# The first layer norm of a fused layer: ScalarE evicts the transposed tiles, VectorE scales all tiles first, and the last outputs are stored one by one

### What is the reference?

```python
xn  = layernorm(x)                        # 8 x 2048 x 1024, no gamma
# attention branch: a second layer norm, gamma and beta, then gated linear attention
xn2 = layernorm(xn) * gamma + beta
q, k, v = heads(xn2 @ Wq), heads(xn2 @ Wk), heads(xn2 @ Wv)
alpha = sigmoid(heads(xn2 @ Wa + ba));  k = k / max(norm(k), 1e-12)
S_t = alpha_t * S_(t-1) + k_t v_t^T;  o_t = S_t q_t          # scan over 2048 tokens
attn = o @ Wo + xn
# feed-forward branch, ternary weights (-1, 0, 1) with a scale per output
h = silu((xn @ w1.T) * w1_s) * ((xn @ w2.T) * w2_s)          # 1024 -> 4096: "U"
h = gelu((h @ h1.T) * h1_s)                                  # 4096 -> 4096
h = gelu((h @ h2.T) * h2_s)                                  # 4096 -> 4096
out = x + attn(xn) + (h @ w3.T) * w3_s                       # 4096 -> 1024
```

### What does the change do?

Four things are changed. In the first half's layer norm ScalarE copies the transposed tiles to xn (xn_back0) and signals it with ac_xe. VectorE does the statistics and scalings of all eight tiles before any gated product, and ScalarE's root for the second layer norm is taken for all tiles at once, behind one multiply of VectorE (ln_var2). GpSimd's loads of U's first three weight tiles wait for x's 2nd, 5th and 7th tile, and the load of the constants is issued behind x's 5th. TensorE's transposes of tiles 6 and 7 both stand ahead of the third unit. At the end of the second half, the last four outputs are stored one by one.

```diff
@@ -217,6 +217,9 @@
         pe_tx = sem("pe_tx")
         pe_t2 = sem("pe_t2")
         ve_xe = sem("ve_xe")
+        ac_xe = sem("ac_xe")
+        ac_r1 = sem("ac_r1")
+        ve_r1 = sem("ve_r1")
         ac_x2 = sem("ac_x2")
         u1_ld = sems("u1_ld", 3)
         u2_ld = sems("u2_ld", 3)
@@ -299,7 +302,9 @@
         ban, gam, bet, s1c, s2c, hs1c, hs2c, s3c = (col[name] for name, _ in CONSTS)
         S_bf = [sb(f"Sbf{p}", [128, 128], BF16) for p in range(NIC)]
         stats = [sb(f"stats{i}", [128, 12], F32) for i in range(3)]
-        mvcol = [sb(f"mvcol{i}", [128, 8], F32) for i in range(NT128)]
+
+        mvall = sb("mvall", [128, NT128 * 8], F32)
+        mvcol = [mvall[:, 8 * i:8 * i + 8] for i in range(NT128)]
         cc = sb("cc", [128, 2], F32)
         cend = [sb(f"cend{p}", [128, NCH], F32) for p in range(NIC)]
         ring_base = top
@@ -470,7 +475,7 @@
 
             for tt in range(NT128):
                 load_x(0, tt)
-                if tt == 1:
+                if tt == 4:
                     sp.dma_start(out=cv[:, :], in_=cv_d[:, :]).then_inc(vec_ld, 16)
             for h in range(2):
                 t0h = h * TH
@@ -526,9 +531,11 @@
                 load_res(1)
                 next_x(3)
                 for c in range(LAYER_PAIRS[2]):
-                    sp.wait_ge(ve_out, N_W * h + 4 * (c + 1))
-                    for q in range(4):
+
+                    one = h == 1 and c == LAYER_PAIRS[2] - 1
+                    for n, q in enumerate((0, 3, 1, 2)):
                         i = 4 * c + q
+                        sp.wait_ge(ve_out, N_W * h + 4 * c + (n + 1 if one else 4))
                         sp.dma_start(out=rows(out_d, c + LAYER_PAIRS[2] * (q // 2), q % 2),
                                      in_=res_t[i % 8][:, :]).then_inc(out_st[i % 8], 16)
                     if c < 2:
@@ -599,11 +606,11 @@
                                   fill=0.0, base=0, pattern=[[1, 128]], channel_multiplier=-1))
             done(gp.memset(e2[0:64, 0:64], 1.0))
             done(gp.memset(e2[64:128, 64:128], 1.0))
-            gp.wait_ge(x_ld[3], 16)
+            gp.wait_ge(x_ld[1], 16)
             load_u(0, 0)
-            gp.wait_ge(x_ld[5], 16)
+            gp.wait_ge(x_ld[4], 16)
             load_u(0, 1)
-            gp.wait_ge(x_ld[7], 16)
+            gp.wait_ge(x_ld[6], 16)
             load_u(0, 2)
 
             for h in range(2):
@@ -643,10 +650,10 @@
 
             def turn_xn(g):
                 pe.wait_ge(ve_sc, g + 1)
-                if g >= NT128:
-                    pe.wait_ge(ve_xe, g)
-                elif g >= 2:
-                    pe.wait_ge(ve_xe, g - 1)
+                if g > NT128:
+                    pe.wait_ge(ve_xe, g - NT128)
+                elif 2 <= g < NT128:
+                    pe.wait_ge(ac_xe, g - 1)
                 for dc in range(NDC):
                     op = pe.transpose(pT_xn[ln_bank(g)][:, dc * 128:(dc + 1) * 128],
                                       xn_tl(g)[:, dc * 128:(dc + 1) * 128], ident_b[:, :])
@@ -669,14 +676,14 @@
                 for tt in range(4):
                     turn_xn(tt)
 
-                pe.wait_ge(ve_xe, 4)
+                pe.wait_ge(ac_xe, 4)
                 gate_and_value(0, 0)
                 turn_xn(4)
                 turn_xn(5)
                 gate_and_value(0, 1)
                 turn_xn(6)
+                turn_xn(7)
                 gate_and_value(0, 2)
-                turn_xn(7)
 
 
             def turn(h, st, n):
@@ -956,9 +963,11 @@
             ln()
             pe.wait_ge(gp_const, 14)
             for h in range(2):
-                pe.wait_ge(ve_xe, NT128 * (h + 1))
                 if h:
+                    pe.wait_ge(ve_xe, NT128)
                     pe.wait_ge(ve_out, N_W * h - 4)
+                else:
+                    pe.wait_ge(ac_xe, NT128)
                 slots(h)
                 layers(h)
 
@@ -1001,6 +1010,12 @@
                 elif g >= NT128 + 2:
                     ve.wait_ge(pe_t2, g - 1)
                 ve.tensor_scalar(ln2_tl(g), xn_tl(g), mvcol[g % NT128][:, 7:8], None, ALU.mult).then_inc(ve_ln, 1)
+
+
+            def ln_var2():
+                mv = mvall[:, :].rearrange("q (t c) -> q c t", c=8)
+                ve.wait_ge(ac_r1, 1)
+                ve.tensor_tensor(mv[:, 5, :], mv[:, 1, :], mv[:, 4, :], ALU.mult).then_inc(ve_r1, 1)
 
             def xn_back(g):
                 ve.wait_ge(pe_tx, g + 1)
@@ -1081,15 +1096,21 @@
             def ln():
                 ln_stats(0)
                 ln_stats(1)
-                for tt in range(NT128):
-                    ln_scale(tt)
-                    if tt + 2 < NT128:
-                        ln_stats(tt + 2)
-                    xn_back(tt)
-                    if tt == NT128 - EARLY:
-                        ve.wait_ge(vec_ld, 16)
-                    if tt >= NT128 - EARLY:
-                        gated(0, tt - NT128 + EARLY)
+                ln_scale(0)
+                ln_stats(2)
+                ln_scale(1)
+                ln_stats(3)
+                ln_scale(2)
+                ln_scale(3)
+                for tt in range(4, NT128):
+                    ln_stats(tt)
+                    if tt > 4:
+                        ln_scale(tt - 1)
+                ln_scale(NT128 - 1)
+                ln_var2()
+                ve.wait_ge(vec_ld, 16)
+                for k in range(EARLY):
+                    gated(0, k)
 
 
             def ln_ahead(h, st, n):
@@ -1188,6 +1209,7 @@
                     if 0 <= j < N_W:
                         xt = xf_t[j % 8][:, :]
                         ve.wait_ge(xf_ld[j % 8], 16 * (2 * h + j // 8 + 1))
+                        ve.wait_ge(ac_xe, NT128)
                         ve.tensor_tensor(xt, xt, cols(xn, j // NTT, j % NTT), ALU.add).then_inc(ve_xf, 1)
 
                     for q in range(NPC - 1):
@@ -1354,6 +1376,18 @@
                                     scale=mv[:, 4:5]))
                 ac.activation(mv[:, 7:8], mv[:, 6:7], AF.Exp, scale=-0.5).then_inc(ac_r2, 1)
 
+
+
+            def ln_front0(g):
+                mv = mvcol[g]
+                ac.wait_ge(ve_st, g + 1)
+                chain(ac.activation(mv[:, 2:3], mv[:, 1:2], AF.Ln, bias=cc[:, 0:1]))
+                ac.activation(mv[:, 3:4], mv[:, 2:3], AF.Exp, scale=-0.5).then_inc(ac_rs, 1)
+
+            def xn_back0(g):
+                ac.wait_ge(pe_tx, g + 1)
+                ac.copy(tile_cols(xn, g), pT_xn[ln_bank(g)][:, :]).then_inc(ac_xe, 1)
+
             def xn2_back(g):
                 ac.wait_ge(pe_t2, g + 1)
                 for dc in range(NDC):
@@ -1406,11 +1440,29 @@
 
 
             def ln():
-                for tt in range(NT128):
-                    ln_front(tt)
+                mv = mvall[:, :].rearrange("q (t c) -> q c t", c=8)
+                ln_front0(0)
+                ln_front0(1)
+                xn_back0(0)
+                ln_front0(2)
+                xn_back0(1)
+                ln_front0(3)
+                xn_back0(2)
+                xn_back0(3)
+                for tt in range(4, NT128):
+                    ln_front0(tt)
+                xn_back0(4)
+                xn_back0(5)
+                ac.activation(mv[:, 4, :], mv[:, 2, :], AF.Exp, scale=-1.0).then_inc(ac_r1, 1)
+                ac.wait_ge(ve_r1, 1)
+                chain(ac.activation(mv[:, 6, :], mv[:, 5, :], AF.Ln, bias=cc[:, 0:1]))
+                ac.activation(mv[:, 7, :], mv[:, 6, :], AF.Exp, scale=-0.5).then_inc(ac_r2, NT128)
                 ac.wait_ge(vec_ld, 16)
-                for k in range(EARLY):
-                    silu(0, k)
+                silu(0, 0)
+                xn_back0(6)
+                silu(0, 1)
+                xn_back0(7)
+                silu(0, 2)
 
 
             def ln_ahead(h, st, n):
```

### What does the profiler show before the change?

How to read it: one execution, slowest core, us unless ns; L and a number is a source line. 1 busy time by engine, 2 the same in 40 slices (tenths; PEclk the granted TensorE clock), 3 DMA queues, 4 the chain that set the end, 5 groups by cost and what they waited for, 6 DMA issues and landing times.

```text
span 2393.8 us, 31577 instructions; the slowest of 8 cores (2390.2 to 2393.8 us)
## 1 busy us (share of the span) xinstructions
PE 2350.3 (98%) x11360; PEld 1076.3 (45%) x11360; DVE 954.5 (40%) x1321; ACT 663.1 (28%) x1098; POOL 239.1 (10%) x462
## 2 busy tenths in 40 slices
PE   6999999999999999999999999999999999999998
PEld 3444444444444444444444444444444444444443
DVE  5467842222243222227544777322222522222253
ACT  4787211111111111112326851111111111111110
POOL 1111100000000000000011111000000000000000
PEclk9999999999999999999999999999999999999999
DMA  7345965555554545557963469545455555555576
GB/s 145 56 75 87 155 138 88 88 89 88 87 88 85 88 85 89 86 90 143 192 116 61 74 105 166 115 80 91 85 89 88 89 88 88 89 88 88 86 133 133
DMA packets 84965, 239.11 MB, mean 100 GB/s; under 512 B 9424, under 2 KB 9552, under 8 KB 84304
## 3 DMA queue, kind: packets, MB, share of 16 engines
q0 software_dynamic: 63936, 195.06, 49.2%
q1 hardware_dynamic: 20880, 42.03, 7.2%
HBM read 415.32 MB, written 16.78 MB: 181 GB/s over the span
## 4 chain that ended last, share of the span: by engine, by line
PE 94%; DVE 2%; issue 1%; ACT 1%; DMA 1%; SPq 0%; DVEq 0%; ACTq 0%
PE pX L898 41%; PE pZ L898 20%; PE pu L701 10%; PE pY L898 10%; PE pu L742 5%; PE pG L794 3%; DMA xin<-x 1%; PE pG L803 1%; PE pH L890 1%; PE pG L890 1%; PE pT_x L663 0%; DVE xn_tile L992 0%; PE pH L865 0%; PE pH L874 0%; ACT L1472 0%
## 5 line engine op out<-in xcount | busy, mean ns | idle before, releaser
L898 PE MATMUL pX<-region,ring 128*128 128x512 bf16 x4608 | 1030.3, 379 | 0.0
L898 PEld LDWEIGHTS pX<-region,ring 128*128 128x128 bf16 x4608 | 450.7, 98 | 542.5
L898 PE MATMUL pZ<-region,ring 128*128 128x512 bf16 x2304 | 520.8, 379 | 0.5 <-DVE ring L1249 0.5
L898 PEld LDWEIGHTS pZ<-region,ring 128*128 128x128 bf16 x2304 | 225.3, 98 | 272.0 <-issue 0.6
L1287 DVE TENSOR_TENSOR ring<-ring,ring 128x2048 bf16<-128x2048 bf16 x72 | 88.2, 1225 | 588.5 <-PE pY L898 588.5
L898 PE MATMUL pY<-region,ring 128*128 128x512 bf16 x1152 | 260.4, 379 | 0.0
L1272 DVE TENSOR_TENSOR ring<-ring,ring 128x2048 bf16<-128x2048 bf16 x72 | 88.2, 1225 | 385.7 <-PE pX L898 385.7
L898 PEld LDWEIGHTS pY<-region,ring 128*128 128x128 bf16 x1152 | 112.7, 98 | 135.7
L701 PE MATMUL pu<-xn,w1b 128*128 128x512 bf16 x576 | 139.2, 385 | 2.2 <-DVE xn L1007 2.2
L584 POOL DMA_DIRECT2D ring<-h2t x128 | 67.5, 530 | 706.0 <-PE pX L898 549.0
L701 PE MATMUL pu<-xn,w2b 128*128 128x512 bf16 x576 | 137.7, 382 | 0.0
(11 more groups left out here) (134 smaller groups left out, 1793.1 us busy)
## 6 DMA issues: line engine op xcount, KB each, us to landing
ring<-h1t POOLq DMA_DIRECT2D x128, 512.0 KB, 7.0
ring<-h2t POOLq DMA_DIRECT2D x128, 512.0 KB, 6.9
w1b<-w1t POOLq DMA_DIRECT2D x64, 256.0 KB, 5.4
w2b<-w2t POOLq DMA_DIRECT2D x64, 256.0 KB, 6.3
ring<-w3t POOLq DMA_DIRECT2D x32, 512.0 KB, 10.7
xin<-x SPq DMA_DIRECT2D x16, 512.0 KB, 9.3
xf_t<-xf SPq DMA_DIRECT2D x32, 256.0 KB, 6.1
res<-xf_t SPq DMA_DIRECT2D x32, 256.0 KB, 10.5
```

Of the source, the lines that this page charges most:

```text
L898: op = pe.matmul(bank[:, :], w[:, kc * 128:(kc + 1) * 128], region[b][:, kc * 512:(kc + 1) * 512], start=(start and kc == 0), stop=True, s ...
```

### How long did it take before?

| | us |
|---|---|
| time before, median of 3 | 2398.97 (2396.8 to 2795.78) |
| profiled execution, its own time | 2395.41 |
| its span, slowest core (all: 2390.2 to 2393.8) | 2393.8 |
| TensorE busy | 2350.3 (98%) |
| VectorE busy | 954.5 (40%) |
| ScalarE busy | 663.1 (28%) |
| chain that ended last | TensorE 94%, VectorE 2%, issue 1%, ScalarE 1%, DMA 1% |

### What happened to the run time?

Change in run time: -0.37%.

The changed kernel takes 2388.02 us (median of 8 runs) against 2397.06 us before: 0.9963 of the time before, with a 95% interval of 0.995 to 0.9975, some 9 us. (Executions in which a die ran at a lower clock are left out of all ratios and comparisons; they make the upper ends of some ranges far higher.) The slowest core's span fell from 2393.8 to 2386.1 us.

The account below looks back on a forecast made before the run. TensorE was taken to bound the kernel (94% of the chain of waits). 6.6 us from the start and 2.5 us from the tail, in sum 9 us, led from 2398.97 to about 2390 us, range 2384 to 2396.

Parts of the forecast that it names:

- Only the start and the tail can move: Whole span: the chain of waits is 94% TensorE, so only TensorE's ragged start and the tail behind its last product move.
- The first product at 19.5 us: Start: U's first product at about 19.5 us instead of 21.26 us, 1.8 us earlier, with U's first weights competing with x's tiles.
- One ScalarE eviction: First layer norm: one ScalarE copy of a transposed tile takes 1 us, between VectorE's 0.67 us and 2.90 us for eight small copies.
- From there 7 us of half speed, two full units, four transposes and 1 us of waiting: Start, behind U's first product: these, with transposes at 2.5 us, put the fourth unit at about 37.5 us, 6.6 us earlier.
- That shift should last to the end: From the fourth unit on: TensorE is bound, so the 6.6 us won at the start should last to the end.
- The tail, 2.5 us: End: four stores were issued together over 1.79 us behind the last output; with three already gone, 2.5 us less.
- The strongest way to slower: Start: early weights delay x, longer ScalarE queue holds gated products, TensorE starts later at lower clock; about 2404 us; over 2% slower 0.01.

### Why was the prediction right?

It forecast a drop of 9 us to 2390 us, with a range of 2384 to 2396 us; the time fell by 9 us to 2388.02 us. The 2 us between the two times lie in the start of the sum, 2398.97 us from three executions, where eight gave 2397.06 us. The mechanism was right at the start and at the end of the program; that the drop agrees to a tenth of a microsecond is luck, as the terms show below.

The main cause of the gain is the order of VectorE's work in the first layer norm, worth about 5 of the 7.8 us won at the start. (U is the first product of the feed-forward branch; a unit of it is a gate and a value product, eight matmuls each, and VectorE multiplies the two, the gated product. Where no core is named, times are means of the 8 cores.) Before, VectorE worked tile by tile through one queue, and its copy of the fifth transposed tile stood ahead of the sixth scaling and the eighth tile's statistics (before, timeline):

```profile
28.38 0.69 DVE L1007 COPY xn<-pT_xn 128x1024 bf16<-128x1024 bf16 x1 [5.11 <-PE pT_xn L651]
28.99 0.80 DVE L992 TENSOR_SCALAR xn_tile<-xin,mvcol 128x1024 bf16<-128x1024 f32 x1
29.71 0.69 DVE L981 BATCH_NORM_STATS2 stats<-xin 128x6 f32<-128x512 f32 x1
...
35.02 0.75 DVE L1017 SCALAR_TENSOR_TENSOR region<-pu,cv,save 128x512 bf16<-128x512 f32 x1 [3.14 <-ACT save L1373]
35.69 0.80 DVE L992 TENSOR_SCALAR xn_tile<-xin,mvcol 128x1024 bf16<-128x1024 f32 x1
```

That copy idled 5.11 us for a transpose that TensorE did behind U's first unit, and x's last statistics, ScalarE's table load and the first gated product queued up behind it; the next scaling came last, and TensorE idled 2.67 us and then ran at a granted clock of 0.57 for 4 us. The Trainium skill, page "TensorE: Matmul & The Clock Gate", section "Architectural detail: the array is 16× 32×32, not 1× 128×128", says that the queues of ScalarE and VectorE are strictly first in, first out; the 5.11 us agree. With the whole change the fourth gated product came 7.8 us earlier (47.27 to 39.50 us). With VectorE's old order put back (and with it the eighth transpose behind the third unit), while ScalarE still evicted, only 2.4 us of this stayed; with the evictions put back on VectorE and the order kept, 5.1 us stayed. ScalarE's part is second, 2.7 us here and 1.5 us against a second execution of the new start (40.64 us): it makes the copies of the fifth and sixth tile beside VectorE's last two scalings, where VectorE made them behind these and ahead of the small multiply for the second layer norm, on which the table load waits. What the single root for all tiles, the later load of the constants and the eighth transpose's new place are worth by themselves was not tested.

- *Only the start and the tail can move.* This held for what was won: the 7.77 us reached at the fourth gated product stand unchanged at the end of the second stage of large products, a thousand us later, and the second half's large layers took 846.06 us before and 846.07 us after.
- *The first product at 19.5 us.* It came at 18.9 us, 2.6 us earlier instead of 1.8 us. One ScalarE eviction, put at 1 us, took 1.01 us.
- *From there 7 us of half speed, two full units, four transposes and 1 us of waiting, so the fourth unit at 37.5 us, 6.6 us earlier.* On the slowest core the first unit got through in about 5.6 us, since its second eight products took 2.40 us after the first eight's 3.57 us; the wait was 1.69 us, and the fourth unit started at 35.27 us. The mean gain of 7.8 us shows the term too small by 1.2 us.
- *That shift should last to the end.* This is the step that failed. Of 7.8 us, 5.9 us are left at the last output. The second half's layer norm, which runs under the first half's third stage, waits for x tiles: that stage took 109.2 us before (109.6 us in a second profile) and 110.4 us after, and the stretch from there to the second half's first large pair grew by another 0.67 us. On the slowest cores TensorE's wait for a scaled tile there was 4.8 us in three parts before and 6.7 us at once after. With the old stores put back, the stage took 111.0 us, with the new stores alone 111.1 us, so neither edit alone is shown to be the cause, and it stays open.
- *The tail, 2.5 us.* It gave 3.1 us (6.03 to 2.93 us from the last output to the end), and 3.0 us with the stores changed alone.
- *The strongest way to slower: early weights delay x, and the longer ScalarE queue brings back the lower clock.* Half of this happened: TensorE started earlier all the same, but x was delayed, and the lower clock came back on some cores. With the loads put back behind x's 4th, 6th and 8th tile the first product came 2.0 us later than in the changed kernel, since it waited 2.7 us or more for its weights, but VectorE then waited for none of the last x tiles, and TensorE's wait ahead of the third unit was 1.7 us on every core. With the early loads VectorE waited up to 1.7 us for x's eighth tile. In the changed kernel the clock fell again on one core of eight, where the wait ahead of the third unit was 3.03 us, and its fourth gated product came at 41.66 us instead of 38.4 to 40.2 us on the others; with the same start and the old stores it fell on four cores, behind waits of 3.02 to 3.71 us. The early loads are not shown to gain: the fourth gated product came at 40.60 us without them, and at 39.50 and 40.64 us with them.

So two terms were too small, by 1.2 and 0.6 us, and one loss of 1.9 us was left out: 6.6 + 2.5 = 9.1 us were forecast and 7.8 + 3.1 - 1.9 = 9.0 us came. The errors cancelled.

### What carries over to other kernels?

On an engine that works in order, look for the instruction that waits longest and ask what stands behind it that could have been done meanwhile: moving work that depends on nothing ahead of it won more here than moving work to an idle engine. A gain at the program's start can shrink at the next place that waits for a transfer (here 1.9 of 7.8 us, with the cause open); look there before counting it in full. When the last outputs come apart in time, store each as it comes.

### What did the runs show of the hardware that was not expected?

The length of an idle gap alone does not tell whether TensorE's clock falls. Behind a gap of 1.69 us (changed kernel, slowest core) and one of 2.48 us (evictions put back on VectorE, core 7) the granted clock stayed at 1.00; behind one of 3.07 us (same kernel, core 0) it was 0.50 over the next 6 us, that is the lower level of 1.2 GHz. With the evictions on VectorE, core 0's fourth gated product came 11.1 us behind its first and core 7's 8.2 us: 0.6 us more of waiting went with 2.9 us more of time. But behind one and the same gap of 2.67 us in the kernel before, the granted clock was 0.57 over 4 us on the slowest core, where eight products then took 3.32 us, and stayed at 1.00 on core 2 of that kernel's second execution, where eight took 1.89 us (timeline of that core; then, by stretch, its length, the busy time and instructions of TensorE, its weight loads, VectorE, ScalarE and GpSimd, the granted clock, and DMA):

```profile
35.61 0.61 PE L651 MATMUL pT_xn<-ident_b,xn_tile 128*128 128x128 bf16 x8 [2.67 <-DVE xn_tile L992]
36.05 1.89 PE L701 MATMUL pu<-xn,w1b 128*128 128x512 bf16 x8
```

```profile
36.00:40.00 4.00, 4.00 (x28) 2.06 (x25) 2.07 (x3) 0.69 (x1) 0.00 (x0) 1.00 0.06 12
```

The rows do not show the first slow stretch either: before, between 21 and 27 us, the granted clock reads 1.00 while eight products took 3.57 us, nearly twice what they take later (1.89 us).

```profile
21.00:27.00 6.00, 5.74 (x14) 2.05 (x15) 2.17 (x5) 1.97 (x9) 0.90 (x2) 1.00 1.07 164
```

So the length of a product, not the granted clock alone, tells how fast TensorE runs at the start.
